# Parts of q and k copied from SBUF straight into the stacked tiles, without the DRAM buffer between

### What is the reference?

```python
def block(x, ctx):
    q = (layernorm(x) @ w_q.T)          # 16 heads x 16 dims
    k, v = ctx @ w_k.T, ctx @ w_v.T
    x = x + softmax(mask(q @ k.T / 4)) @ v @ w_o.T      # causal, per head
    h = layernorm(x)
    # three trees of depth 4: each token goes to one of 16 leaves, a two-layer MLP
    q, k, v = fff(h, "q"), fff(h, "k"), fff(h, "v")
    return x + softmax(q @ k.T / 16) @ v                # one head of 256
```

### Which lines change?

The DRAM buffer, its stores and the waits on them go. Each group of 4 heads of q and of k is filled by four transfers from the SBUF tiles of the parts, 16 dims each (64 KB, 64 pieces of 1 KB into 16 partitions of 4 KB), instead of two transfers of 128 KB from DRAM. The heads of a group are now every second head, so that a partition stride of 2 picks them; the value matmul and the division follow that order. ScalarE's overwriting of q_hi waits for the stacks of the batch two before, instead of the stores.

```diff
-STACKS = 4
-QP, KP = 3, 2
-UNLOADS = 16 * (QP + KP)
+STACKS = 8
...
-            def unload(b, n, s, m):
...
-                for r, part in enumerate((hi, lo, hi) if m == 0 else (hi, lo)):
-                    sp.dma_start(parts_dram[s][m, :, r].rearrange("c p k -> p c k"), part[s][:].bitcast(FP)).then_inc(unloaded[s], 16)
-
             def stack(b, s, r, ms=(0, 1)):
                 ge(sp, st_ps, PAIRS * (b - 2) + 2 * r + 2)
                 c, par = r // HQ, r % HQ
                 hs = slice(4 * r, 4 * r + 4)
-                for m, full in enumerate((q4, k4)):
-                    src = parts_dram[s][m, c].rearrange("r (d e n) k -> e (r d) (n k)", e=HQ, n=4)[par]
-                    if m in ms:
-                        for x in range(2):
-                            first = x * DK if m == 0 else 0
-                            sp.dma_start(full[s][2 * DK * x:2 * DK * (x + 1), hs, :].bitcast(FP).rearrange("p h k -> p (h k)"),
-                                         src[first:first + 2 * DK, :]).then_inc(stacked[r][s], 16)
+                for m in ms:
+                    full, order, hi_sem, lo_sem = ((q4, (q_hi, q_lo, q_lo, q_hi), qh_sb, ql_sb),
+                                                   (k4, (k_hi, k_lo, k_hi, k_lo), kh_sb, kl_sb))[m]
+                    sp.wait_ge(hi_sem, b + 1)
+                    sp.wait_ge(lo_sem, b + 1)
+                    for x, part in enumerate(order):
+                        sp.dma_start(full[s][DK * x:DK * (x + 1), hs, :].bitcast(FP).rearrange("p h k -> p (h k)"),
+                                     part[s][par:P:HQ, c, :].bitcast(FP)).then_inc(stacked[r][s], 16)
...
-                if has(b, 2):
-                    unload(b + 2, n + 1, u, 0)
...
                 if has(b, 2):
-                    sp.wait_ge(unloaded[u], UNLOADS * (n + 1) + 16 * QP)
-                    unload(b + 2, n + 1, u, 1)
-                    stack(b + 2, u, 0, ms=(0,))
-                    sp.wait_ge(unloaded[u], UNLOADS * (n + 2))
-                    stack(b + 2, u, 0, ms=(1,))
+                    stack(b + 2, u, 0)
...
-                                  vp[u][:, kt, t, :],
+                                  vp[u][:, kt, (c * 4 + g) * HQ + par, :],
...
-                        ge(act, unloaded[u], UNLOADS * (n + 1))
+                        for r in range(4):
+                            act.wait_ge(stacked[r][u], 16 * STACKS * (n + 1))
...
-                nc.vector.tensor_tensor(arow[:].rearrange("p t (c e g k) -> p (t c) e g k", c=C, e=HQ, g=4)[:, :, par],
+                nc.vector.tensor_tensor(arow[:].rearrange("p t (c g e k) -> p (t c) e g k", c=C, e=HQ, g=4)[:, :, par],
```

More of the change, by code:

```diff
@@ L84, in build @@
         xs_dram = [nc.dram_tensor(f"xs_dram{t}", [ROWS, D], FP, kind="Internal").ap() for t in range(TREES)]
-        parts_dram = [nc.dram_tensor(f"parts_dram{i}", [2, C, QP, P, S], FP, kind="Internal").ap() for i in range(2)]
         ys_dram = [nc.dram_tensor(f"ys_dram{t}", [ROWS, D], FP, kind="Internal").ap() for t in range(TREES)]
@@ L205, in build @@
         stacked = [sems(f"stacked_r{r}_") for r in range(4)]
-        unloaded = sems("unloaded")
         passed = sem("passed")
@@ L301, in load_xr @@
                 sp.dma_start(xr[s][:], x[bass.ds(b * S, S), :].rearrange("(t p) d -> p t d", p=P)).then_inc(xr_in[s], 16)
-            def landed(n):
-                return 16 * STACKS * n
-            def unload(b, n, s, m):
[L309 to L314, removed]
-                for r, part in enumerate((hi, lo, hi) if m == 0 else (hi, lo)):
-                    sp.dma_start(parts_dram[s][m, :, r].rearrange("c p k -> p c k"), part[s][:].bitcast(FP)).then_inc(unloaded[s], 16)
             def stack(b, s, r, ms=(0, 1)):
@@ L418, in ramp @@
                     load_c(b, b)
-                unload(0, 0, 0, 1)
                 load_x(2, 0)
-                sp.wait_ge(unloaded[0], 16 * KP)
                 for r in range(4):
                     stack(0, 0, r, ms=(1,))
-                unload(0, 0, 0, 0)
-                sp.wait_ge(unloaded[0], UNLOADS)
-                for r in range(2):
+                for r in range(4):
                     stack(0, 0, r, ms=(0,))
[L430 to L434, removed]
                 for r in range(2):
@@ L437, in ramp @@
                 load_c(2, 0)
-                sp.wait_ge(unloaded[1], UNLOADS)
                 for r in range(2):
```

### Where does the old version spend its time?

The page is one execution under the profiler, slowest core; times in us unless marked ns, Lnnn a source line. Parts: engine busy times, 40 slices in busy tenths (PEclk is TensorE's granted clock), DMA queues, the critical chain, the costliest instruction groups (busy, mean ns, idle before and its releaser), DMA issues.

```text
span 698.3 us, 14814 instructions
## 1 busy us (share of the span) xinstructions
PE 609.7 (87%) x5131; PEld 509.1 (73%) x5131; DVE 438.0 (63%) x1511; ACT 297.0 (43%) x482; POOL 235.8 (34%) x298
## 2 busy tenths in 40 slices
PE   8679999989999999998989687499948889788997
PEld 7567788878878878887878576488826657676995
DVE  3846678878878978897888656445412424154664
ACT  4105454444444544454445320178705645532322
POOL 5600101322422333234331444400175346355341
PEclk9759999999999999999999886699967998999999
DMA  6898979889988999999884896689966978845552
GB/s 190 253 316 235 274 248 274 239 241 292 275 250 283 302 268 272 284 294 290 252 257 144 266 263 161 206 289 321 388 216 239 314 261 294 268 143 162 174 169 88
DMA packets 105015, 173.78 MB, mean 249 GB/s; under 512 B 14128, under 2 KB 73200, under 8 KB 104944
## 3 DMA queue, kind: packets, MB, share of 16 engines
q1 hardware_dynamic: 93088, 146.03, 67.7%
q0 software_dynamic: 9216, 25.18, 11.6%
q10 hardware_dynamic: 2640, 1.65, 0.9%
HBM read 92.59 MB, written 79.69 MB: 247 GB/s over the span
## 4 chain that ended last, share of the span: by engine, by line
PE 37%; DMA 20%; SPq 13%; another core or an unknown queue 12%; issue 9%; DVE 4%; ACT 4%; POOL 0%; DVEq 0%; ACTq 0%; POOLq 0%
DMA parts_dram<-k_lo 9%; SPq L330 7%; DMA parts_dram<-q_hi 6%; PE banks L808 4%; PE banks L819 4%; DMA k<-parts_dram 4%; PE banks L834 3%; PE banks L524 3%; PE banks L876 3%; PE banks L539 3%; PE banks L897 3%; PE banks L551 2%; SPq L316 2%; DVE mneg L1166 2%
## 5 line engine op out<-in xcount | busy, mean ns | idle before, releaser
L1526 POOL DMA_INDIRECT xs_dram<-xn2s,place x96 | 95.3, 993 | 179.1 <-ACT pt L928 148.2
L1166 DVE TENSOR_REDUCE mneg<-banks 128x2 f32<-128x512 f32 x240 | 121.9, 549 | 51.1 <-PE banks L540 48.1
L928 ACT ACTIVATE pt<-banks 128x768 f32<-128x768 f32 x128 | 103.5, 810 | 111.9 <-PE banks L552 92.6
L539 PE MATMUL banks<-k,q 107*128 107x256 f32 x240 | 77.2, 373 | 21.9 <-DMA k<-parts_dram 13.1
L551 PE MATMUL banks<-q,k 109*128 109x256 f32 x256 | 74.8, 344 | 1.9 <-DMA q<-m_lo 0.2
L539 PEld LDWEIGHTS banks<-k,q 107*128 107x128 f32 x240 | 46.8, 195 | 33.4 <-DMA k<-parts_dram 18.6
L1383 DVE COPY wb<-tables 128x128 f32 x96 | 21.6, 225 | 71.7 <-remote 44.6
L808 PE MATMUL banks<-ident,xb 128*128 128x128 f32 x288 | 43.0, 297 | 17.2 <-ACT xbT L1022 10.3
L567 PE MATMUL banks<-pt,vp 128*32 128x256 f32 (+1 forms) x1024 | 55.8, 336 | 2.2 <-ACT pt L928 2.2
L552 PE MATMUL banks<-q,k 109*128 109x128 f32 x256 | 57.6, 225 | 0.0
L1585 POOL DMA_INDIRECT q_all<-ys_dram,place x32 | 30.4, 950 | 73.3 <-DMA ys_dram<-yb 56.0
(11 more groups left out here) (177 smaller groups left out, 1312.4 us busy)
## 6 DMA issues: line engine op xcount, KB each, us to landing
ys_dram<-yb SPq DMA_DIRECT2D x36, 512.0 KB
xb<-xs_dram SPq DMA_DIRECT2D x35, 512.0 KB
k<-parts_dram SPq DMA_DIRECT2D x128, 128.0 KB
q<-parts_dram SPq DMA_DIRECT2D x128, 128.0 KB
xs_dram<-zero SPq DMA_DIRECT2D x45, 256.0 KB
parts_dram<-q_hi SPq DMA_DIRECT2D x32, 256.0 KB
xs_dram<-zero SPq DMA_DIRECT2D x18, 384.0 KB, 4.7
tables<-leafw SPq DMA_DIRECT2D x16, 257.0 KB
```

The source lines that it names most:

```text
L539: mm(ps[:, 0:S], q[0:KN, t, P:S], k[0:KN, t, :], start=True, stop=True)
L928: nc.scalar.activation(pt[:, 2 * p:2 * p + 2, :], st_banks(b, p)[:, :, 0:S + P], ACT.Exp, scale=SC).then_inc(exp_sb, 1)
L1166: last = nc.vector.tensor_reduce(mneg[1 - u][:, t, 2 * j:2 * j + 2], S_BANKS[:, :, cols], axis=AX.X, op=ALU.max, negate=True)
L1526: gp.indirect_dma_start(xs_dram[tree], bass.IndirectOffsetOnAxis(ap=place[:, k:k + 1], axis=0), xn2s[m % RING][:, t, :], None).then_inc(sc ...
```

### How long did it take before?

| | |
|---|---|
| median of 3 runs | 705.42 us (700.55 to 707.45) |
| profiled execution | 700.45 us, span 698.3 us, mean granted clock 0.932 |
| busy, share of span | PE 87%, PE weight load 73%, DVE 63%, ACT 43%, POOL 34% |
| DMA | 173.78 MB, 105015 packets, mean 249 GB/s |
| chain that ended last | PE 37%, DMA 20%, SyncE's queue 13%; DMA parts_dram<-k_lo alone 9%, parts_dram<-q_hi 6% |

### Did it help?

New time over old: 1.1055, so slower.

The changed kernel takes 775.58 us (median of 10 runs, 771.44 to 781.06) against 701.46 us for the kernel before in the same comparison: ratio 1.1055, 95% interval 1.1015 to 1.1095. It is slower by 10.6%, where 692 us had been forecast.

The account below looks back on a forecast made before the run. The prediction took TensorE, busy 245.87 of 260 us, to leave the attention stage at most 14 us; 8 us from its waits and some 5 in the ramp gave 705 - 13 = 692 us, 8 times in 10 between 679 and 711.

Parts of the forecast that it names:

- the sum of SyncE's issues: On SyncE per attention step: 32 stacks and 7 other issues, 16.4 us, estimated at 18 us, fitting a 23.1 us step.
- the price of a copy: On SyncE's queue: each of the 39 issues a step was taken at 0.42 us.
- waits for data through DRAM: In the attention stage, 90 to 350 us: 13.1 us of TensorE's waits end with k transfers out of the DRAM buffer.
- The 8 us forecast as the gain of the steps: In the attention steps: of 13 us of waits 8 come back, the rest staying as waits on the eight-fold groups.
- The other side: SyncE becomes the limit, some 14 steps each end about 1 us later, near 717 us; slower by over 1%: 0.19.
- The ramp: At the start: the DRAM round trip before the first scores and before batch 1 goes, gaining some 5 us.

### Why was the prediction wrong?

**The main cause.** In the changed kernel the pace is set by SyncE's issuing of transfers. A step has 32 copies from SBUF to SBUF, whose issues start 0.64 us apart: 32 x 0.64 = 20.5 us. On average 9 other transfers (zero fills, loads, a store) and some copies whose issue takes longer add 7.3 us. SyncE waits for next to nothing (2.0 us in 260 us, where it waited for 51.3 us before), and a step takes 28.0 us, against 23.0 us before. Over the 12 steps with copies that is 60 us of the 73 us by which the profiled executions differ. With half as many copies of full size from batch 2 on the kernel took 691.5 us; with all of them at half size it took 774.7 us. The bytes are the same in the two; the number of issues differs.

**The step that failed: the sum of SyncE's issues, and in it the price of a copy.** The prediction counted 39 issues a step, 32 of them the new transfers, at 0.42 us each, a price read from the loads out of DRAM. It rounded the sum up to 18 us and found that it fits in a step of 23.1 us. The runs showed 27.8 us. A copy from SBUF to SBUF took 0.59 us to issue, 0.64 us with the gap behind it, so 32 of them took 20.5 us and not 13.4. The rest took 7.3 us where the forecast left 4.6: the other transfers are 9 a step and not 7, because the loads of the leaf weights were not counted, and some issues took over 1 us.

The price of a copy makes most of the loss. With 32 transfers a step that read DRAM, issued at 0.42 us, and no store to wait for, the kernel took 707.2 us and 22.5 us a step. With 32 copies of zeros from SBUF to SBUF, issued at 0.59 us, it took 771.1 us. But at 0.42 us, too, SyncE was issuing for 22 of the 22.5 us, and not for 18, and the kernel was 1.0% slower than the kernel before (interval 0.6 to 1.5%). So at the price that was assumed the forecast gain did not come either; what the four stores that this run makes in the ramp cost of that was not measured.

The trace of the kernel before had nearer rows for the price: ScalarE copies the row maxima from SBUF to SBUF in every step. They are here by source line (ns min/median/max):

```profile
L980 ACTq DMA_DIRECT2D q<-m_hi x16: 510/511/603, 42.1 to 381.7; - x16
L982 ACTq DMA_DIRECT2D q<-m_lo x15: 609/613/1348, 42.7 to 365.0; - x15
```

These are 16 KB each, and the second, issued right behind the first, took 0.61 us. At 0.61 us and a gap of 0.05, 32 copies come to 21 us and with 7 other issues of about 0.6 us to 25 us, which no longer fits in the 23 us of a step before.

**What was right.** That waits for data through DRAM cost TensorE time: without the round trip, and with half of the copies, TensorE ran at 21.5 us a step, busy for 258.56 of 260 us. The 8 us forecast as the gain of the steps were rather too few: 12 steps gained 17 us there. That the run with half of the copies, at 691.5 us, comes near the forecast of 692 us is chance: it is not the changed kernel, and it gained 17 us in the steps and lost about 8 us in the ramp, where 8 and 5 us of gain had been forecast.

**The other side, named but priced too low.** SyncE as the limit was given as the strongest way to a slower kernel, at 1 us in each of some 14 steps and 717 us (705 + 14 would be 719). It was the right mechanism; it cost 5.0 us a step. It was SyncE's issuing that mattered and not the queues behind it: the DMA engines' share fell from 0.92 to 0.60. When ScalarE issued 8 of the 32 copies, with the same transfers, the kernel took 722.4 us, 53 us less.

**The ramp was misjudged in the same way.** A gain of 5 us was expected from dropping the round trip before the first scores and before batch 1. The 16 k copies of batch 0 are issued first and keep SyncE until 23.4 us; the first q copy starts at 23.4 us, where the first q load had started at 23.7 us. What the wait gave back, the issues took, and batch 1's copies came later still: its first scores start at 43.8 us, where they had started at 39.0 us. With the copies of batches 0 and 1 as they are and half of the others, the first x1 store came 7.8 us later than in the kernel before (103.3 against 95.5 us). So about 8 us were lost in the ramp in place of 5 gained. The other 11.5 of the 19.3 us by which the changed kernel's first x1 store is late go with the copies of batches 2 and 3, which it issues ahead of that store.

The Trainium skill, page "DMA: Bandwidth & Descriptors", section "Issuing engines are not separate DMA queues", calls the time to initiate a DMA "usually small relative to the DMA itself". For one copy the changed kernel's trace agrees: one that was issued in 0.59 us landed after 2.35 us. But the 32 issues of a step add up to 20.5 us there, nearly the 21.5 us that TensorE needs for a step, and the measurement decides. The same page, "Rules for kernel authors", advises to coalesce small transfers. The run with copies of half the size agrees: its transfers of 32 KB cost as much to issue as those of 64 KB.

### What carries over to other kernels?

Before a large transfer is split into many small ones, add up the issuing queue's time for one step, the number of issues times the price, with the other transfers that the queue issues, and hold it against the step of the engine that sets the pace. Take the price from a transfer of the same kind, with the same memories on both sides, and from start to start: with 32 transfers a step at 0.42 us an issue the kernel was 1% slower here, at 0.59 us 10%. A queue that shows long waits in the profile has room for more issues; once those waits are spent, each further issue lengthens the step, and then fewer transfers or a second issuing engine help, while smaller transfers don't.

### What did the runs show of the hardware that was not expected?

The price of an issue on SyncE went with the kind of transfer and not with its size or pieces: 0.59 us for copies from SBUF to SBUF of 64 pieces of 1 KB, of 32 such pieces, and of 16 pieces of 3 KB; 0.42 us for loads from DRAM of 32 and of 16 pieces of 4 KB. Why a copy costs more was not tried further.

The time recorded for an issue also depends on what was issued ahead of it. The load of ct is the same transfer in the kernel before and in the changed one; behind loads from DRAM it is recorded with a median of 424 ns, behind copies with 585 ns:

```profile
L296 SPq DMA_DIRECT2D ct<-ctxT x16: 418/424/477, 1.3 to 336.5; - x16
```

```profile
L292 SPq DMA_DIRECT2D ct<-ctxT x16: 458/585/1763, 1.3 to 405.7; - x16
```

So part of a row's duration seems to be the rest of its predecessor's, which no run isolates; what a kind of transfer costs is safer read from the distance between starts in a run of that kind (0.64 us for copies) than from one row.
